# Expert tiles of 128 token rows, two of them worked as one pair, in a two-layer transformer with experts

## The chip, the cores and the metric

The kernel runs on one core of one Trainium2 chip. The metric is the device time of one execution in microseconds. A core has a matrix engine (TensorE, PE in the profile, with its weight loads shown as PEld), a vector engine (VectorE, DVE), a scalar engine (ScalarE, ACT), GpSimd (POOL), and SyncE (SP), which here only issues DMAs. Each engine takes its instructions in program order from its own sequencer, and they meet by semaphores only.

## The reference

Two layers over x of shape (4, 1024, 256). Each layer is attention followed by a mixture of experts, both on a layer norm that is scaled and shifted by a small table computed from a condition, and both added to x through a gate. Of the experts this matters:

```python
gates = softmax(xf @ gw.T + gate_b)              # 4096 tokens, 8 experts
_, top_idx = top_k(gates, 2)                     # two experts for each token
# layer 0, H = 1024
h = silu(xm @ W1.T + b1);  out += mask * (h @ W2.T + b2)
# layer 1, H = 512
h = gelu(z @ W1 + b1);     out = sum over the two experts of w * (h @ W2 + b2)
```

So there are 2 x 4096 = 8192 pairs of a token and an expert, and how many fall to each expert is known only when the kernel runs. Width is 256 before and after the hidden layer.

## The kernel before, in words

Per layer the program runs `project`, `attend`, `out_project` and `moe`, each a block of its own that ends before the next starts. `moe` is five blocks in a row: `moe_input` (norm, gate logits, the token rows as two float16 halves, high and low), `moe_route` (top two, and for each of the 8192 pairs a slot), `moe_weights` (weights as float16 halves; GpSimd scatters the token rows to their slots in the DRAM tensor `xs_d`), `moe_tiles`, and `moe_combine` (GpSimd gathers each token's two result rows from `ys_d` and VectorE adds them to x).

`moe_route` gives each expert a run of whole tiles of `ROWS` = 256 slots, its tokens first and the rest of its last tile empty. The table `owner` (one int32 for each tile, in SBUF) names each tile's expert. The number of tiles is fixed at `XT` = 2 x 4096 / 256 + 7 = 39, which is enough for every possible routing, and all 39 are worked. The routing chain of VectorE (L1575 to L1599) has operations whose width follows `XT` and `M` = 4096 / `ROWS`.

`moe_tiles` loops over the 39 tiles; the body of each hardware loop holds two tiles (`par` 0 and 1). PE's order is `first(j+1)`, `turned(j+2)`, `second(j)`:

- `turned` (L1673) turns the 256 token rows of a tile with 8 transposes of 128 columns into `pt`; VectorE copies them to `xT` in one operation (L1765).
- `first` (L1678 to L1688) reads the tile's expert from `owner` into a register of PE's sequencer (`value_load`, L1678). For each of the NH = H / 128 blocks of the hidden layer (8 in layer 0, 4 in layer 1) it issues 6 matmuls (L1687): 2 blocks of depth times 3 products of high and low halves. The weights `w1[e]` are the stationary operand, and the 256 token columns move. Their address depends on the register. Two blocks m fill one PSUM bank of `ph` and make a group g.
- ScalarE (`hidden`, L1735 in layer 0, L1737 in layer 1) takes one block of 128 x 256 in each operation and applies bias and function, with the expert's bias column addressed by a register of its own.
- VectorE (`tile`, L1771 and L1773) splits each group into high and low halves `hh`.
- `second` (L1693 to L1703) reads the expert again (L1693); for the two halves a of 128 tokens it issues 3 x NH matmuls (L1701) each, with `hh` stationary and `w2[e]` (256 columns, addressed by the register) moving. VectorE (`out`, L1752 to L1761) adds the bias and scales, and SP stores the tile to `ys_d`.

VectorE's order is `tile(j+1)`, `turned(j+2)`, `out(j)`; ScalarE's is `hidden(j)` one after the other; SP's is a load four tiles ahead and then the store of tile j. `first(j+1)` waits for `xT_ready`, that is for the copy L1765 of tile j+1.

In front of the scatter GpSimd fills `xs_d` with zeros during attention (L838, 13 transfers of 768 KB in each layer).

Of the kernel before, what the change touches and what calls it, by code (L numbers as in the profile page):

```python
# [16 lines left out]
P = 128  # L17
# [11 lines left out]
ROWS = 256  # L29
XT = 2 * N_TOK // ROWS + EXPERTS - 1  # L30

# [10 lines left out]
def constants():  # L42
# [13 lines left out]
    out["c_iota"] = np.tile(np.arange(64, dtype=np.float32), (P, 1))  # L56
# [22 lines left out]
class Program:  # L79
# [1392 lines left out]
    def moe_route(self, layer):  # L1472
# [3 lines left out]
        with ExitStack() as ctx:  # L1476
            sb = lambda n, s, t=F32: self.sb(ctx, T + n, s, t)
            sem = lambda n: self.sem(ctx, T + n)
            iota = sb("iota", [P, 64])
# [121 lines left out]
    def moe_tiles(self, layer):  # L1601
# [3 lines left out]
        with ExitStack() as ctx:  # L1605
# [16 lines left out]
            xT = half(2 * 2 * DC * ROWS).rearrange("p (b h c n) -> p b h c n", b=2, h=2, c=DC)  # L1622
            hh = half(2 * NH * 2 * ROWS).rearrange("p (b m h n) -> p b m h n", b=2, m=NH, h=2)
# [9 lines left out]
            with nc.Block() as block:  # L1633
                @block.sync
                def _(sp):
# [4 lines left out]
                    def load(j, par):  # L1640
                        sp.dma_start(xr[:, par, :, :], self.xs_d[layer][bass.ds(j * ROWS, ROWS), :].rearrange("(a p) n -> p a n", p=P)).then_inc(x_in[par], 16)

                    def turn(j, par, more):
# [5 lines left out]
                        sp.dma_start(self.ys_d[bass.ds(j * ROWS, ROWS), :].rearrange("(a p) n -> p a n", p=P), y[:, par, :, :]).then_inc(y_out[par], 16)  # L1649
# [5 lines left out]
                    with sp.Fori(0, (XT - 4) // 2) as r:  # L1655
                        for par in range(2):
                            turn(2 * r + par, par, True)
                    for j in range((XT - 4) // 2 * 2, XT):
                        turn(j, j % 2, j + 4 < XT)
                    for par in range(2):  # L1660
                        sp.wait_ge(y_out[par], 16 * len(range(par, XT, 2)) + 16)

                @block.tensor
                def _(pe):
# [213 lines left out]
```

## Time and profile before

| what | value |
|---|---|
| median of 3 runs | 2801.69 us (2798.85 to 2810.32) |
| profiled execution, its time | 2796.79 us |
| profiled execution, its span | 2794.9 us |
| mean granted clock of TensorE | 0.857 |
| PE busy | 2081.2 us (74%) |
| DVE busy | 1661.0 us (59%) |
| ACT busy | 1221.4 us (44%) |
| POOL busy | 564.4 us (20%) |
| `moe_tiles` of layer 0 | about 865 to 1295 us |
| `moe_tiles` of layer 1 | about 2449 to 2700 us |

The span runs from the first to the last instruction of the core; the time is some 2 us longer. Busy time of PE is a union of matmuls whose ends are modelled, so neighbouring matmuls overlap in it and the distance from one start to the next is the true pace. [...]

### The profile page before, as it was taken

How to read it: one execution, taken by the hardware profiler on the slowest of the kernel's cores; microseconds unless marked ns; L12 is line 12 of the kernel's file. 1: busy time of each engine (PE TensorE's matmuls, PEld its weight loads, DVE VectorE, ACT ScalarE, POOL GpSimd, SP SyncE). 2: the span in 40 equal slices, each digit the busy share in tenths (PEclk: the TensorE clock that was granted, in tenths of full speed). 3: DMA queues.
4: the chain of work that ended last, by engine and by line, in shares of the span. 5: the costliest groups of instructions: out<-in, count | busy, mean ns of one | idle time of the engine just before them, and what ended most of it. 6: DMA issues, size and time to landing. Idle time of an engine off the chain costs nothing. (4 is left out here: it accounts for less than half of the span.)

```text
span 2794.9 us, 54006 instructions
## 1 busy us (share of the span) xinstructions
PE 2081.2 (74%) x16380; PEld 1452.6 (52%) x16381; DVE 1661.0 (59%) x3394; ACT 1221.4 (44%) x2728; POOL 564.4 (20%) x466
## 2 busy tenths in 40 slices
PE   5986999985488999995098499989898432089950
PEld 2764666655476999994044144444443432077740
DVE  3764555547455565664489477767673785145546
ACT  2762555554363444441066166656566442133320
POOL 1552000001480000003657200000000034600026
PEclk8998999996568999997599599999999755599985
DMA  4348655402362111113325834443400013422244
GB/s 142 125 161 159 130 127 127 97 15 76 129 230 68 49 49 49 45 48 126 111 102 187 134 80 88 86 86 74 86 24 14 27 42 114 150 94 82 83 149 145
DMA packets 215953, 273.19 MB, mean 98 GB/s; under 512 B 26180, under 2 KB 163172, under 8 KB 215268
## 3 DMA queue, kind: packets, MB, share of 16 engines
q1 hardware_dynamic: 197796, 216.96, 30.0%
q0 software_dynamic: 17696, 54.02, 5.6%
q8 instruction: 91, 1.49, 0.2%
q14 instruction: 82, 0.67, 0.1%
q10 hardware_dynamic: 288, 0.05, 0.0%
HBM read 157.93 MB, written 112.23 MB: 97 GB/s over the span
## 5 line engine op out<-in xcount | busy, mean ns | idle before, releaser
L765 DVE TENSOR_REDUCE a_mx<-a_pmx 128x1 f32<-128x512 f32 (+5 forms) x928 | 530.3, 620 | 312.0 <-PE a_pmx L680 150.6
L816 ACT ACTIVATE a_probs<-a_pst 128x256 f32<-128x256 f32 (+3 forms) x1344 | 507.3, 434 | 378.7 <-PE a_pst L700 160.3
L675 PE MATMUL a_pmx<-a_Ks,a_Qs 96*128 96x256 bf16 (+3 forms) x1280 | 373.2, 314 | 61.2 <-DMA a_V<-v_d 51.9
L695 PE MATMUL a_pst<-a_Qs,a_Ks 99*128 99x256 bf16 (+3 forms) x1344 | 372.6, 300 | 45.8 <-issue 20.1
L1687 PE MATMUL m_ph<-m_zh,m_w 128*128 128x256 f16 x2808 | 322.8, 274 | 18.4 <-DVE m_zh L1765 18.2
L1701 PE MATMUL m_py<-m_w,m_zh 128*128 x2808 | 319.3, 273 | 0.2 <-issue 0.2
L1687 PEld LDWEIGHTS m_ph<-m_zh,m_w 128*128 x2808 | 273.1, 98 | 59.7 <-issue 25.1
L1701 PEld LDWEIGHTS m_py<-m_w,m_zh 128*128 128x128 f16 x2808 | 268.1, 98 | 35.4 <-issue 0.8
L1824 POOL DMA_INDIRECT m_got<-m_ys_d,m_slot x128 | 127.4, 996 | 767.0 <-issue 766.4
L675 PEld LDWEIGHTS a_pmx<-a_Ks,a_Qs 96*128 96x128 bf16 x1280 | 127.1, 100 | 220.1 <-DVE a_mx L765 121.6
L709 PE MATMUL a_pacc<-a_probs,a_V 128*32 128x256 f32 (+3 forms) x2688 | 238.9, 436 | 0.0
L695 PEld LDWEIGHTS a_pst<-a_Qs,a_Ks 99*128 99x128 bf16 x1344 | 131.2, 98 | 185.9 <-ACT a_probs L816 96.3
L1771 DVE CAST m_zh<-x_res 128x512 f16<-128x512 f32 x234 | 99.5, 425 | 207.4 <-ACT x_res L1737 103.8
L1735 ACT ACTIVATE x_res<-m_ph,m_b,m_s 128x256 f32<-128x256 f32 x312 | 157.2, 561 | 126.3 <-PE m_ph L1687 116.6
L838 POOL DMA_DIRECT2D xs_d<-a_zero x26 | 22.0, 848 | 782.6 <-PE a_pacc L709 782.6
L1773 DVE TENSOR_TENSOR m_zh<-x_res,m_zh 128x512 f16<-128x512 f32 x234 | 162.1, 693 | 8.1
L1102 POOL DMA_INDIRECT xs_d<-m_zh,m_slot x128 | 147.4, 1152 | 39.5 <-issue 39.5
L1673 PE MATMUL m_pt<-ident_h,m_zh 128*128 128x128 f16 x624 | 48.9, 224 | 121.5 <-DMA m_zh<-xs_d 121.5
L700 PE MATMUL a_pst<-window,ident_bf 128*128 128x256 bf16 (+1 forms) x576 | 132.6, 258 | 0.0
L557 PE MATMUL p_pqk<-p_hT,p_w 128*128 128x512 f32 x256 | 126.3, 617 | 0.0
L680 PE MATMUL a_pmx<-window,ident_bf 128*128 128x256 bf16 (+1 forms) x512 | 123.9, 273 | 0.0
L526 PE MATMUL p_ptr<-ident,p_xn 128*128 128x128 f32 x128 | 28.3, 306 | 125.5 <-DVE p_xn L446 125.0
(213 smaller groups left out, 3299.6 us busy)
## 6 DMA issues: line engine op xcount, KB each, us to landing
parts_d<-p_part SPq DMA_DIRECT2D x64, 384.0 KB, 3.3
a_Qs<-parts_d SPq DMA_DIRECT2D x192, 128.0 KB, 5.3
a_Ks<-parts_d SPq DMA_DIRECT2D x192, 128.0 KB, 6.5
xs_d<-a_zero POOLq DMA_DIRECT2D x26, 768.0 KB, 6.2
m_zh<-xs_d SPq DMA_DIRECT2D x78, 256.0 KB, 2.7
m_ys_d<-x_res SPq DMA_DIRECT2D x78, 256.0 KB, 2.2
v_d<-p_vt SPq DMA_DIRECT2D x16, 1024.0 KB, 4.5
a_V<-v_d SPq DMA_DIRECT2D x32, 512.0 KB, 8.1
```

What stands on the lines that cost most here:

```text
L675: mm = nc.tensor.matmul(pmx[:, u % NB, o:o + cols], Qs[par][0:KROWS, h, i * P:(i + 1) * P], Ks[par][0:KROWS, h, ks[0] * P:ks[0] * P + cols ...
L695: mm = nc.tensor.matmul(out[:, q0:q1], Ks[par][:, h, j * P:(j + 1) * P], Qs[par][:, h, g0:g1], start=True, stop=not masked, skip_group_che ...
L700: mm = nc.tensor.matmul(out[:, q0:q1], self.ident_bf[:, :], mask[:, 1, m0:m0 + q1 - q0], start=False, stop=True, skip_group_check=True)
L709: mm = nc.tensor.matmul(pacc[32 * h:32 * h + 32, q0:q1], V4[par][:, j, h, :], probs[:, (par * NV + v) % 2, h, q0:q1], start=(k == 0), stop ...
L765: nc.vector.tensor_reduce(mx[:, part, hs[0]:hs[0] + len(hs), i], src, AX.X, ALU.max).then_inc(m_done, 1)
L816: nc.scalar.activation(probs[:, (hg * NV + v) % 2, h, q0:q1], pst[:, u % NB, q0:q1], ACT.Exp, scale=HD ** -0.5).then_inc(exp_done, 1)
L1102: pool.indirect_dma_start(self.xs_d[layer][:, :], bass.IndirectOffsetOnAxis(ap=self.slot[:, k, t:t + 1], axis=0), self.zh[:, t, :, :].rear ...
L1687: mm = nc.tensor.matmul(ph[:, (G * par + g) % 4, q * ROWS:(q + 1) * ROWS], self.w1[:, bass.ds(e, 1), c, wp, m * P:(m + 1) * P].rearrange(" ...
L1701: mm = nc.tensor.matmul(py[:, a, 0:D], hh[:, par, m, hp, a * P:(a + 1) * P], self.w2[:, bass.ds(e, 1), m, wp, :].rearrange("p a n -> p (a ...
L1735: nc.scalar.activation(hf[:, g % 2, q, :], ph[:, (G * par + g) % 4, q * ROWS:(q + 1) * ROWS], func, bias=col(self.b1), scale=col(self.s1)) ...
L1773: nc.vector.tensor_tensor(lo, hf[:, g % 2, :, :], hi, ALU.subtract).then_inc(lo_done, 1)
L1824: pool.indirect_dma_start(got[:, t % NG, k, :], None, self.ys_d[:, :], bass.IndirectOffsetOnAxis(ap=self.slot[:, k, t:t + 1], axis=0)).the ...
```

## The change

`ROWS` becomes 128 and `XT` becomes 2 x 4096 / 128 + 8 = 72 tiles, each with an expert of its own in `owner`. The new `XP` = 36 counts pairs of tiles and `PROWS` = 256 the rows of a pair. The loops of all engines run over the 36 pairs, in the buffers, transfers and semaphore counts that a tile of 256 had. `turned`, the copy L1765 and VectorE's `tile` are the same for a pair as they were for a tile. In `first` each block m now has 12 matmuls of 128 columns instead of 6 of 256, six for each half a with that half's expert, and both experts are loaded at its head. In `second` each half a loads its own expert. ScalarE does two operations of 128 x 128 for each block m, VectorE's `out` loads an expert for each half. In the routing `M` becomes 32 and `XT` 72, and the zero fill has 12 transfers in each layer.

```diff
-ROWS = 256
-XT = 2 * N_TOK // ROWS + EXPERTS - 1
+ROWS = 128
+XT = 2 * N_TOK // ROWS + EXPERTS
+XP = XT // 2
+PROWS = 2 * ROWS
...
                     def first(j, par):
-                        e = nc.tensor.value_load(self.owner[0:1, bass.ds(j, 1)], min_val=0, max_val=EXPERTS - 1)
+                        es = [nc.tensor.value_load(self.owner[0:1, bass.ds(2 * j + a, 1)], min_val=0, max_val=EXPERTS - 1) for a in range(2)]
                         pe.wait_ge(xT_ready, j + 1)
                         for m in range(NH):
                             g, q = m // 2, m % 2
                             if q == 0:
                                 pe.wait_ge(act_done, NH * j + m + 2)
-                            for c in range(DC):
-                                for i, (wp, xp) in enumerate(PAIRS):
-                                    mm = nc.tensor.matmul(ph[:, (G * par + g) % 4, q * ROWS:(q + 1) * ROWS], self.w1[:, bass.ds(e, 1), c, wp, m * P:(m + 1) * P].rearrange("p a n -> p (a n)"),
-                                                          xT[:, par, xp, c, :], start=(c == 0 and i == 0), stop=(c == DC - 1 and i == 2), skip_group_check=True)
+                            for a, e in enumerate(es):
+                                o = (2 * q + a) * ROWS
+                                for c in range(DC):
+                                    for i, (wp, xp) in enumerate(PAIRS):
+                                        mm = nc.tensor.matmul(ph[:, (G * par + g) % 4, o:o + ROWS], self.w1[:, bass.ds(e, 1), c, wp, m * P:(m + 1) * P].rearrange("p a n -> p (a n)"),
+                                                              xT[:, par, xp, c, a * ROWS:(a + 1) * ROWS], start=(c == 0 and i == 0), stop=(c == DC - 1 and i == 2), skip_group_check=True)
                             mm.then_inc(h_done, 1)
...
                     def second(j, par):
-                        e = nc.tensor.value_load(self.owner[0:1, bass.ds(j, 1)], min_val=0, max_val=EXPERTS - 1)
                         for a in range(2):
-
+                            e = nc.tensor.value_load(self.owner[0:1, bass.ds(2 * j + a, 1)], min_val=0, max_val=EXPERTS - 1)
                             pe.wait_ge(y_taken, 2 * j + a + 1)
...
-                        e = nc.scalar.value_load(self.owner[0:1, bass.ds(j, 1)], min_val=0, max_val=EXPERTS - 1)
+                        es = [nc.scalar.value_load(self.owner[0:1, bass.ds(2 * j + a, 1)], min_val=0, max_val=EXPERTS - 1) for a in range(2)]
...
+                            for a, e in enumerate(es):
+                                col = lambda v: v[:, bass.ds(e, 1), m:m + 1].rearrange("p a m -> p (a m)")
+                                o = (2 * q + a) * ROWS
+                                dst, src = hf[:, g % 2, q, a * ROWS:(a + 1) * ROWS], ph[:, (G * par + g) % 4, o:o + ROWS]
+                                if layer == 0:
+                                    ac = nc.scalar.activation(dst, src, func, bias=col(self.b1), scale=col(self.s1))
+                                else:
+                                    ac = nc.scalar.activation(dst, src, func, bias=col(self.b1))
+                            ac.then_inc(act_done, 1)
...
-                    with pe.Fori(0, (XT - 2) // 2) as r:
+                    with pe.Fori(0, (XP - 2) // 2) as r:
```

## Rows read from the trace of the kernel before

**Rows 1.** Windows view, the two stretches of expert tiles (start:end, busy us, clock, DMA share, GB/s).

```profile
865.00:1295.00 430.00, 428.99 (x4056) 385.22 (x4056) 258.70 (x506) 181.56 (x331) 0.00 (x0) 0.99 0.15 46
2449.00:2700.00 251.00, 231.74 (x2184) 196.81 (x2184) 136.89 (x273) 87.80 (x175) 0.00 (x0) 0.99 0.25 79
```

**Rows 2.** Timeline of PE in layer 0: start, us, engine, line, shapes, count.

```profile
865.62 1.89 PE L1673 MATMUL m_pt<-ident_h,m_zh 128*128 128x128 f16 x16 [10.92 <-DMA m_zh<-xs_d]
...
1213.25 5.40 PE L1687 MATMUL m_ph<-m_zh,m_w 128*128 128x256 f16 x48
1218.49 0.61 PE L1673 MATMUL m_pt<-ident_h,m_zh 128*128 128x128 f16 x8
1218.94 5.40 PE L1701 MATMUL m_py<-m_w,m_zh 128*128 x48
1224.18 5.40 PE L1687 MATMUL m_ph<-m_zh,m_w 128*128 128x256 f16 x48
```

**Rows 3.** Source view of L1687 and L1701, whole span; PEldq is PE's sequencer.

```profile
L1687 PE MATMUL m_ph<-m_zh,m_w x2808: 272/273/421, 867.6 to 2693.4; 128*128 128x256 f16 x188
L1687 PEldq FUSED_REGOPS  x1872: 46/46/51, 867.5 to 2692.7; - x188
...
L1701 PEldq FUSED_REGOPS  x936: 46/46/51, 879.8 to 2697.4; - x188
```

**Rows 4.** Source view of L1687, one `first` of layer 0, 1212.2 to 1217 us.

```profile
L1687 PEldq FUSED_REGOPS  x32: 46/46/51, 1212.3 to 1216.5; - x32
```

**Rows 5.** Source view of L1701, one `second` of layer 0, 1207.5 to 1213 us.

```profile
L1701 PE MATMUL m_py<-m_w,m_zh x46: 272/272/273, 1208.0 to 1212.9; 128*128 x46
L1701 PEldq FUSED_REGOPS  x15: 46/46/51, 1207.6 to 1209.7; - x15
```

**Rows 6.** Source view of L1687, one `first` of layer 1, 2506.4 to 2508.7 us.

```profile
L1687 PEldq FUSED_REGOPS  x16: 46/46/46, 2506.5 to 2508.5; - x16
```

**Rows 7.** Source view of L1678 and L1684, the head of that `first` in layer 0.

```profile
L1678 PEldq FUSED_REGOPS  x2: 42/96/151, 1211.3 to 1211.8; - x2
L1678 PEldq TENSOR_LOAD <-m_owner x1: 309/309/309, 1211.4 to 1211.4; - x1
L1678 PEldq SEQ_ASSERT  x1: 18/18/18, 1212.0 to 1212.0; - x1
...
L1684 PEldq FUSED_REGOPS  x1: 42/42/42, 1212.2 to 1212.2; - x1
```

**Rows 8.** Source view of L1693, the head of the `second` behind it.

```profile
L1693 PEldq TENSOR_LOAD <-m_owner x1: 301/301/301, 1217.4 to 1217.4; - x1
```

**Rows 9.** Timeline of layer 1 around one table load; [idle before <-releaser].

```profile
2499.74 2.79 PE L1687 MATMUL m_ph<-m_zh,m_w 128*128 128x256 f16 x24
...
2501.41 1.28 ACT L1737 ACT_TABLE_LOAD   x1 [3.70 <-PE m_ph L1687]
...
2502.71 1.57 ACT L1737 ACTIVATE x_res<-m_ph,m_b 128x256 f32<-128x256 f32 x4
...
2503.58 0.43 DVE L1771 CAST m_zh<-x_res 128x512 f16<-128x512 f32 x1 [3.26 <-ACT x_res L1737]
...
2505.71 0.68 DVE L1765 COPY m_zh<-m_pt 128x1024 f16<-128x1024 f16 x1
...
2506.64 2.79 PE L1687 MATMUL m_ph<-m_zh,m_w 128*128 128x256 f16 x24 [1.02 <-DVE m_zh L1765]
```

**Rows 10.** Lines by form, ACT: count | busy us, mean ns | idle before.

```profile
L1735 ACT ACTIVATE x_res<-m_ph,m_b,m_s 128x256 f32<-128x256 f32 x312 | 157.2, 561 | 126.3 <-PE m_ph L1687 116.6 <-DVE m_zh L1773 8.6
...
L1737 ACT ACTIVATE x_res<-m_ph,m_b 128x256 f32<-128x256 f32 x156 | 63.4, 473 | 86.3 <-PE m_ph L1687 85.2 <-DVE m_zh L1773 0.8
...
L816 ACT ACTIVATE a_probs<-a_pst 128x256 f32<-128x256 f32 x512 | 170.4, 385 | 142.2 <-PE a_pst L700 108.4 <-PE a_pst L697 32.2
...
L816 ACT ACTIVATE a_probs<-a_pst 128x128 f32<-128x128 f32 x320 | 75.2, 277 | 85.1 <-PE a_pst L700 52.0 <-PE a_pst L697 30.4
```

**Rows 11.** Source view of L1597, the routing's largest operation.

```profile
L1597 DVE TENSOR_TENSOR m_work<-m_e_incl,m_iota x2: 444/444/445, 735.9 to 2348.2; 128x273 f32<-128x273 f32 x2
```

More of the change, by code:

```diff
@@ L55, in constants @@
     out["c_window"] = np.stack([np.concatenate([prev, diag], 1), np.concatenate([diag.T, prev.T], 1)], 1).astype(np.float32)
-    out["c_iota"] = np.tile(np.arange(64, dtype=np.float32), (P, 1))
+    out["c_iota"] = np.tile(np.arange(XT, dtype=np.float32), (P, 1))
     out["c_before"] = (r[:, None] < r[None, :]).astype(np.float32)
@@ L1478, in moe_route @@
             sem = lambda n: self.sem(ctx, T + n)
-            iota = sb("iota", [P, 64])
+            iota = sb("iota", [P, XT])
             low = sb("low", [P, P])
@@ L1640, in load @@
                     def load(j, par):
-                        sp.dma_start(xr[:, par, :, :], self.xs_d[layer][bass.ds(j * ROWS, ROWS), :].rearrange("(a p) n -> p a n", p=P)).then_inc(x_in[par], 16)
+                        sp.dma_start(xr[:, par, :, :], self.xs_d[layer][bass.ds(j * PROWS, PROWS), :].rearrange("(a p) n -> p a n", p=P)).then_inc(x_in[par], 16)
                     def turn(j, par, more):
@@ L1654, in _ @@
                         load(j, j % 2)
-                    with sp.Fori(0, (XT - 4) // 2) as r:
+                    with sp.Fori(0, (XP - 4) // 2) as r:
                         for par in range(2):
                             turn(2 * r + par, par, True)
-                    for j in range((XT - 4) // 2 * 2, XT):
-                        turn(j, j % 2, j + 4 < XT)
+                    for j in range((XP - 4) // 2 * 2, XP):
+                        turn(j, j % 2, j + 4 < XP)
                     for par in range(2):
-                        sp.wait_ge(y_out[par], 16 * len(range(par, XT, 2)) + 16)
+                        sp.wait_ge(y_out[par], 16 * len(range(par, XP, 2)) + 16)
                 @block.tensor
@@ L1713, in _ @@
                             second(j, par)
-                    for j in range((XT - 2) // 2 * 2, XT):
-                        if j + 1 < XT:
+                    for j in range((XP - 2) // 2 * 2, XP):
+                        if j + 1 < XP:
                             first(j + 1, (j + 1) % 2)
-                        if j + 2 < XT:
+                        if j + 2 < XP:
                             turned(j + 2, j % 2, 16 * (j // 2) + 32)
@@ L1732, in hidden @@
                                 act.wait_ge(lo_done, G * j + g + 1)
-                            col = lambda a: a[:, bass.ds(e, 1), m:m + 1].rearrange("p a m -> p (a m)")
-                            if layer == 0:
-                                nc.scalar.activation(hf[:, g % 2, q, :], ph[:, (G * par + g) % 4, q * ROWS:(q + 1) * ROWS], func, bias=col(self.b1), scale=col(self.s1)).then_inc(act_done, 1)
-                            else:
-                                nc.scalar.activation(hf[:, g % 2, q, :], ph[:, (G * par + g) % 4, q * ROWS:(q + 1) * ROWS], func, bias=col(self.b1)).then_inc(act_done, 1)
-                    with act.Fori(0, XT // 2) as r:
+                            for a, e in enumerate(es):
[7 more added lines that the diff above has]
+                            ac.then_inc(act_done, 1)
+                    with act.Fori(0, XP // 2) as r:
                         for par in range(2):
                             hidden(2 * r + par, par)
-                    for j in range(XT // 2 * 2, XT):
+                    for j in range(XP // 2 * 2, XP):
                         hidden(j, j % 2)
@@ L1777, in _ @@
                     tile(0, 0)
-                    with dve.Fori(0, (XT - 2) // 2) as r:
+                    with dve.Fori(0, (XP - 2) // 2) as r:
                         for par in range(2):
@@ L1782, in _ @@
                             out(2 * r + par, par, 16 * r + 16)
-                    for j in range((XT - 2) // 2 * 2, XT):
-                        if j + 1 < XT:
+                    for j in range((XP - 2) // 2 * 2, XP):
+                        if j + 1 < XP:
                             tile(j + 1, (j + 1) % 2)
-                        if j + 2 < XT:
+                        if j + 2 < XP:
                             turned(j + 2, j % 2)
```

8 lines of the change are left out of this document (4 added, 4 removed).

## Prediction, written before the changed kernel ran

> **What bounds the kernel now.** I read the windows view first, and of it the two stretches in which the expert tiles run, because only they change in kind [rows 1]. In the first, layer 0, PE is busy for 429 of 430 us; in the second, layer 1, for 232 of 251. [...]
>
> The timeline of PE shows the pace in layer 0 [rows 2]. One tile runs from 1213.25 to 1224.18 us: 10.93 us, the same for all 39. Of it `first` has 48 matmuls of 256 columns in 5.24 us (109 ns from start to start), `turned` 8 of 128 columns in 0.45 us (56 ns), and `second` again 48 in 5.24 us. Nothing lies between them. So 39 x 10.93 = 426.3 us go by columns streamed.
>
> In layer 1 two tiles take 12.76 us: one tile, from 2499.74 to 2506.64, takes 6.90 us [rows 9], the next 5.86 us (24 + 8 + 24 matmuls are 2.62 + 0.45 + 2.62 = 5.7 us by the paces above). The longer one has a stall of 1.02 us that the copy L1765 releases. The chain behind it is first group, table load of ACT (1.28 us), four ACT operations, VectorE's two groups, copy. That makes 6.38 us for a tile, 39 x 6.38 = 248.8 us.
>
> Last the source views, for what busy time leaves out: PE's own sequencer. Because the weights' address depends on the expert, the sequencer computes it: 1872 register operations on L1687 for 2808 matmuls, two for every three, and 936 on L1701, one for every three [rows 3]. They are 46 ns long, but they come much further apart. In a `first` of layer 0, 32 of them run from 1212.3 to 1216.5 with three computed waits between: 4.2 us over 31 steps, less 3 x 0.1 for the waits (the step from the wait's operation at 1212.2 to the first address at 1212.3 [rows 4, 7]), is 126 ns each. In a `first` of layer 1, 16 in 2.0 us with one wait: 127 ns [rows 6]. There PE had just been idle [rows 9], so its queue was not full: this is the sequencer's own pace, matmuls and loads between them included. In a `second` of layer 0, 15 in 2.1 us with three waits: 129 ns, and they all lie in the half a=0, which ends near 1210; the half a=1 reuses its addresses [rows 5]. So today a `first` of 48 matmuls costs the sequencer about 4.3 us and PE 5.24 us. The sequencer is ahead, but by less than a fifth.
>
> **The change part by part.**
>
> *Fewer tiles.* 39 tiles become 36 pairs with as many rows each. At today's pace that is 3 x 10.93 + 3 x 6.38 = 51.9 us less.
>
> *Columns.* A `first` of a pair in layer 0 has 96 matmuls of 128 columns. At the 56 ns of the transposes [rows 2] PE needs 5.34 us, 0.1 more than now; in layer 1, 48 need 2.67 us. `turned` and `second` stream the same columns. PE alone would take 11.03 us for a pair in layer 0. The row has only 8 in a row, with fixed addresses; 0.61/8 = 76 ns is the most it allows, if nothing overlapped. So 5.3 to 7.3 us; I take 5.34, the distance from start to start.
>
> [...]
>
> *Address arithmetic of `first`.* Half a has the expert of tile 2j+a, so each address is now needed for two experts: 64 register operations in layer 0, 32 in layer 1. With the waits as they are, the sequencer needs 4.3 + 32 x 0.127 = 8.4 us in layer 0, and 2.13 + 16 x 0.127 = 4.2 us in layer 1 [rows 4, 6]. PE would need 5.34 and 2.67. What hid the arithmetic was the 109 ns that each matmul took; with 56 ns three matmuls cover 167 ns, and two register operations take 254. So PE waits for its sequencer, matmul by matmul.
>
> *Address arithmetic of `second`.* The half a=1 can't reuse the addresses of a=0. Register operations go from 16 to 32 in layer 0 and from 8 to 16 in layer 1, at 129 ns [rows 5]. With 4 and 2 computed waits: 32 x 0.129 + 0.4 = 4.5 us, and 16 x 0.129 + 0.2 = 2.3 us.
>
> *Value loads.* The head of `first` runs from 1211.3 (register operation) over the load of 0.31 us and the check at 1212.0 to the first address at 1212.3: 1.0 us, of which 0.75 is the load with what belongs to it [rows 4, 7]. A second load makes it 1.75 us. `second` has one such head now [rows 8], 0.9 us with its wait, and two afterwards: 1.75 us. Until now the sequencer had them in the time it was ahead. When it is the bound they cost their full length, 1.5 us more for a pair than for a tile.
>
> *The sum for a pair, by the sequencer.* Layer 0: first 1.75 + 8.4, transposes 0.3 (16 instructions and a wait), second 1.75 + 4.5, loop branch 0.15 (half of 0.3 for two pairs, an estimate: three register steps): 16.85 us. Layer 1: first 1.75 + 4.2, 0.3, second 1.75 + 2.3, 0.15: 10.45 us. PE's columns in it are 11.0 and 5.8 us. Parts in which PE is the slower (half a `second` of layer 0 has 2.1 us of register operations and 2.6 of columns) only fill the queue for the next head, so they add nothing.
>
> 36 x 16.85 = 607 us against 426: +180. 36 x 10.45 = 376 us against 249: +127. Together +307 us; the fewer tiles are already in it.
>
> *ScalarE.* Layer 0 takes 16 operations of 128 columns for a pair instead of 8 of 256. An ACT operation from PSUM falls by 108 ns from 256 to 128 columns (385 to 277) [rows 10]. Four of layer 1 in a row take 1.57 us [rows 9] with the last lasting 473 ns [rows 10], 366 ns from start to start, which becomes about 258; layer 0 by the same steps from 561 - 107 = 454 to 346. A pair in layer 0 is 16 x 0.35 = 5.6 us plus half a table load, far under 16.85; in layer 1 8 x 0.26 = 2.1 us. Bounds: at the present 366 and 454 ns it would be 2.9 and 7.3 us, still hidden. Its second value load is hidden too, as are VectorE's. Without that cover (PE at 56 ns) layer 1 would feel it: rival 1.
>
> *The chain in layer 1.* From a `first` to the next, through table load and copy, it needs at most 6.90 us now; with 8 smaller ACT operations and a first group that comes at 2.1 instead of 1.3 us, 6.90 + 0.8 + 0.3 = 8.0 us. Less than 10.45, so the stall of 1.02 us goes, and what is late next is the sequencer.
>
> *Routing, loads, fill.* L1597 goes from 273 to 504 elements at about 1 ns each [rows 11], its reduction too, two others from 128 to 256: under 0.8 us a layer on the path, +1 us in all (0 to 2). SP's transfers are as many for a pair as for a tile. One zero transfer of 768 KB less lies beside attention: nothing.
>
> Against the profiled execution's own 2796.8 us (span 2794.9 and 1.9 around it) this makes 2796.8 + 307 + 1 = 3105 us. The median of the runs shown is 4.9 us above the profiled one, 0.2%, which I leave inside the range. Predicted: 3105 us.
>
> **The rivals.**
>
> *1. The sequencer keeps ahead and the change brings what its tile count says (faster).* One mechanism: the number of register operations doesn't grow with the second expert, or they run under the matmuls at less than 83 ns (167/2). Then layer 0 is bound by columns, 36 x 11.03 = 397 us, 29 less. In layer 1 the chain through ACT and the copy decides: 7.40 us with a table load (0.2 later first group, 0.3 for ACT), 6.56 without (5.86 + 0.4 of columns + 0.3), 36 x 6.98 = 251 us, 2 more. 2796.8 - 29 + 2 + 1 = 2771 us. At 63 ns for a matmul, a third of the way to the upper bound, layer 0 would be level and the whole about 2805. For it: PE is at 100% and its sequencer is nowhere in the busy rows. Against: the steps of 127 ns were the same behind an idle PE [rows 6, 9] as in mid-stream [rows 4]. It decides if the steps fall under 83 ns.
>
> *2. The pair of load and matmul has a floor of its own (slower, less so).* With the address arithmetic hidden, a floor for load and matmul can only be put between 56 and 109 ns (a matmul of 256 columns [rows 2]); in the middle, 83 ns, it gives 13.6 us in layer 0 (96 x 0.083 + 5.7) and 7.7 in layer 1 (the mean of 6.90 + 0.7 + 0.3 and 5.86 + 1.4 + 0.3): 490 + 277, that is +92, 2890 us. [...] Nothing in the rows shows such a floor.
>
> *3. The sequencer bounds, and the clock falls too (slower still).* A starved PE streams 11.0 of 16.85 us in layer 0 (66%) and 5.8 of 10.45 in layer 1 (56%). [...] For it: layer 0 has no holes now [rows 1] and would get one of about 1 us at each of three heads in every pair. Against: holes of 1.02 us every 12.8 us in layer 1 leave the clock at 0.99 [rows 1, 9].
>
> **How the numbers follow.** Forecast 0.83, rival 1 0.05, rival 2 0.04, rival 3 0.08. The forecast's own range: register steps of 120 to 135 ns (128 x 36 of them are 64 + 32 + 32 + 16 = 144 for a pair of each layer, 5184 in all, so 8 ns are 41 us) and value loads of 0.6 to 0.9 us (288 of them, 43 us either way), together some 60 us to each side: 3040 to 3165. The range reaches a little into rival 3, to 3200, and to 3030 below. 0.5% is 14 us, about what a measurement of this kernel tells from no change. Faster by more: 0.04 (rival 1 without its upper end); within: 0.01; slower: 0.95.
>
> **What would show it.** In the stretches of expert tiles: PE's register operations twice as many for a pair on L1687's and L1701's successors (3456 and 1728 in all) and still 124 to 130 ns apart; matmul starts in `first` near 90 ns on average instead of 56; idle time of PE before `first` and `second` put down to "issue" and not to DVE or DMA; stretches of some 610 and 378 us; clock at 0.99; DVE's stall row on L1765 gone. Matmuls at 56 ns in `first`, or a stretch of layer 0 under 430 us, would prove the forecast wrong; a pair of 13 to 14 us with the sequencer ahead would be rival 2.

## The result, and the profile after

| | before | after |
|---|---|---|
| median of 4 runs, us | 2800.94 (2798.85 to 2810.32) | 3074.43 (3070.13 to 3075.96) |
| ratio | | 1.0964, 95% interval 1.0947 to 1.0981 |
| span of the profiled execution | 2794.9 | 3074.1 |
| layer 0: stretch of expert tiles, period | 429.1, 10.93 a tile | 593.1, 16.45 a pair |
| layer 1: stretch of expert tiles, period | 250.3, 6.38 a tile | 358.6, 9.95 a pair |
| everything else | 2115.6 | 2122.4 |

9.6% slower, 273 us; 3105 was predicted, 31 us (1.0%) too much. A period is the distance from one `first` to the next, in the middle of a stretch; a stretch goes from the first transpose to the end of the last matmul. The span grew by 279.2 us: 164.0 in the stretch of layer 0, 108.3 in that of layer 1 and 6.8 in all the rest. In the kernels below the rest took 2111 to 2130 us although nothing in it was edited, so 7 us there are no finding.

First the windows of the two stretches, answering to [rows 1], with the same columns: start:end, length, busy us of PE, its weight loads, DVE, ACT and POOL, clock, DMA share, GB/s.

```profile
874.00:1468.00 594.00, 526.75 (x5472) 420.17 (x5472) 243.65 (x467) 237.96 (x594) 0.00 (x0) 0.99 0.10 31
2619.00:2978.00 359.00, 281.61 (x2880) 219.50 (x2880) 127.80 (x252) 103.43 (x306) 0.00 (x0) 0.97 0.16 51
```

PE was busy for 429 of 430 us in layer 0 and is so for 527 of 594. That still looks nearly full, and it misleads: a matmul of `first` is listed as busy for 227 ns (median, in the source view below), while the next starts 87 ns behind it and could start 56 ns behind it (experiment 1), so the short waits between them don't show. The streaming work of a pair is 11.0 of 16.45 us (experiment 2 has a period of 11.05). DVE, ACT and DMA are emptier than before. The clock is 0.99 as before in layer 0 and 0.97 against 0.99 in layer 1.

The timeline of PE in layer 0, answering to [rows 2]: start, length, line, shapes, count, idle time ahead and who ended it.

```profile
937.49 8.52 PE L1691 MATMUL m_ph<-m_zh,m_w 128*128 128x128 f16 x96 [0.95 <-issue]
945.85 0.61 PE L1675 MATMUL m_pt<-ident_h,m_zh 128*128 128x128 f16 x8
946.72 2.79 PE L1704 MATMUL m_py<-m_w,m_zh 128*128 x24 [0.25 <-issue]
949.78 2.79 PE L1704 MATMUL m_py<-m_w,m_zh 128*128 x24 [0.27 <-issue]
953.97 8.53 PE L1691 MATMUL m_ph<-m_zh,m_w 128*128 128x128 f16 x96 [1.40 <-issue]
962.40 0.62 PE L1675 MATMUL m_pt<-ident_h,m_zh 128*128 128x128 f16 x8
963.47 2.79 PE L1704 MATMUL m_py<-m_w,m_zh 128*128 x24 [0.46 <-DVE m_zh L1780]
966.67 2.79 PE L1704 MATMUL m_py<-m_w,m_zh 128*128 x24 [0.40 <-issue]
```

The 96 matmuls of `first` start over 8.36 us, 87 ns apart, though they carry 5.3 us of columns. The 8 transposes between them and `second` still come at 56 ns. Ahead of each part that begins with a value load PE stands idle, and the releaser is mostly "issue": nothing that the profile shows. The row at 963.47 names VectorE instead, as do half of the pairs of layer 0 (18 times, 8.0 us in all). That looks like a coincidence in time: the first address of this part comes at 963.37, 0.1 us ahead of PE as at the other heads, and the sequencer has no pause before it. In layer 1 it is the same picture. VectorE's copy ended a stall of 1.02 us there in every second tile before [rows 9]; now it ends one wait of 0.5 us, at the start of the stretch:

```profile
2767.51 4.29 PE L1691 MATMUL m_ph<-m_zh,m_w 128*128 128x128 f16 x48 [1.67 <-issue]
2771.68 0.62 PE L1675 MATMUL m_pt<-ident_h,m_zh 128*128 128x128 f16 x8
2772.75 1.48 PE L1704 MATMUL m_py<-m_w,m_zh 128*128 x12 [0.45 <-issue]
2774.74 1.48 PE L1704 MATMUL m_py<-m_w,m_zh 128*128 x12 [0.50 <-issue]
2777.45 4.27 PE L1691 MATMUL m_ph<-m_zh,m_w 128*128 128x128 f16 x48 [1.24 <-issue]
```

What stands behind "issue" shows in the source views, where PEldq, PE's sequencer, has rows of its own (count, ns min/median/max, first and last start). Over the whole span, answering to [rows 3]:

```profile
L1691 PEld LDWEIGHTS m_ph<-m_zh,m_w x5184: 95/96/152, 876.7 to 2969.8; 128*128 x200
L1691 PE MATMUL m_ph<-m_zh,m_w x5184: 219/227/314, 876.7 to 2969.8; 128*128 128x128 f16 x200
L1691 PEldq FUSED_REGOPS  x3456: 46/46/56, 876.6 to 2969.7; - x192
...
  issue: 201.1, 143
```

The 201.1 us count the idle time of PE and that of its weight loads. PE alone waits 88.3 us for "issue" ahead of `first` and 41.7 us ahead of `second`.

And of one period of layer 0, line by line in order of time: the addresses of `first` [rows 4], the value loads of `second` [rows 8], its addresses [rows 5], the loop's branch, the value loads of the next `first` [rows 7].

```profile
L1691 PEldq FUSED_REGOPS  x64: 46/46/46, 937.4 to 945.7; - x64
...
L1698 PEldq TENSOR_LOAD <-m_owner x2: 298/300/303, 945.8 to 948.9; - x2
...
L1704 PEldq FUSED_REGOPS  x32: 46/46/46, 946.6 to 951.6; - x32
...
L1711 PEldq ALU_OP  x1: 32/32/32, 951.7 to 951.7; - x1
L1711 PEldq COMPARE_BRANCH  x1: 207/207/207, 951.8 to 951.8; - x1
...
L1680 PEldq TENSOR_LOAD <-m_owner x2: 300/300/300, 952.2 to 953.0; - x2
L1680 PEldq SEQ_ASSERT  x2: 18/18/18, 952.8 to 953.6; - x2
```

From 952.60 to 953.90, where the second load of the next `first` and its check lie, the windows view gives PE and PEld 0.00 us: the sequencer's own work stands in no busy time. The two loads of `second` stand each ahead of the 16 addresses of its half; otherwise each line begins where the one before ends. The sequencer has no pause in these 16.48 us, and the next `first` starts at 953.97, 0.1 us after its first address. The pair behind it takes 16.42 us, again without a pause. The steps in `first` are (8.3 - 0.3)/63 = 127 ns, as in the kernel before.

ScalarE by form, answering to [rows 10] (count | busy us, mean ns | idle before):

```profile
L1741 ACT ACTIVATE x_res<-m_ph,m_b,m_s 128x128 f32<-128x128 f32 x576 | 214.9, 459 | 194.4 <-PE m_ph L1691 191.8 <-DVE m_zh L1780 1.2
L1743 ACT ACTIVATE x_res<-m_ph,m_b 128x128 f32<-128x128 f32 x288 | 80.3, 376 | 135.1 <-PE m_ph L1691 132.4 <-DVE m_zh L1780 2.5
```

Twice as many operations for a pair, 102 and 97 ns shorter each, and it waits for PE.

### The profile page after: what moved, and what is told of

The parts are those of the page before. It is cut to its first block and busy times, and to the rows that moved or that the text cites. A ratio compares the mean times of both kernels' runs of the same rounds, so it can differ in the third digit from the quotient of the medians.

```text
span 3074.1 us, 62237 instructions
## 1 busy us (share of the span) xinstructions
PE 2230.2 (73%) x18492; PEld 1511.7 (49%) x18493; DVE 1639.5 (53%) x3334; ACT 1293.4 (42%) x3122; POOL 564.5 (18%) x464
## 5 line engine op out<-in xcount | busy, mean ns | idle before, releaser
L1691 PE MATMUL m_ph<-m_zh,m_w 128*128 128x128 f16 x5184 | 464.7, 229 | 92.9 <-issue 88.3
L1691 PEld LDWEIGHTS m_ph<-m_zh,m_w 128*128 x5184 | 369.7, 99 | 197.4 <-issue 112.8
L1704 PE MATMUL m_py<-m_w,m_zh 128*128 x2592 | 307.8, 273 | 50.4 <-issue 41.7
L1778 DVE CAST m_zh<-x_res 128x512 f16<-128x512 f32 x216 | 92.1, 426 | 442.2 <-ACT x_res L1741 244.4
L1741 ACT ACTIVATE x_res<-m_ph,m_b,m_s 128x128 f32<-128x128 f32 x576 | 214.9, 459 | 194.4 <-PE m_ph L1691 191.8
L1704 PEld LDWEIGHTS m_py<-m_w,m_zh 128*128 128x128 f16 x2592 | 236.9, 98 | 113.3 <-issue 82.1
L1780 DVE TENSOR_TENSOR m_zh<-x_res,m_zh 128x512 f16<-128x512 f32 x216 | 149.5, 692 | 7.4
L1743 ACT ACTIVATE x_res<-m_ph,m_b 128x128 f32<-128x128 f32 x288 | 80.3, 376 | 135.1 <-PE m_ph L1691 132.4
```

The lines of the kernel that those rows point to most:

```text
L1691: mm = nc.tensor.matmul(ph[:, (G * par + g) % 4, o:o + ROWS], self.w1[:, bass.ds(e, 1), c, wp, m * P:(m + 1) * P].rearrange("p a n -> p (a ...
L1704: mm = nc.tensor.matmul(py[:, a, 0:D], hh[:, par, m, hp, a * P:(a + 1) * P], self.w2[:, bass.ds(e, 1), m, wp, :].rearrange("p a n -> p (a ...
L1741: ac = nc.scalar.activation(dst, src, func, bias=col(self.b1), scale=col(self.s1))
L1780: nc.vector.tensor_tensor(lo, hf[:, g % 2, :, :], hi, ALU.subtract).then_inc(lo_done, 1)
```

## The experiments

The theory: PE's sequencer sets the pace, 127 ns for each register operation of an expert's address and about 0.75 us for each value load, while PE needs 56 ns for a load and matmul of 128 columns. The rivals: a floor of 83 ns for that pair itself; ScalarE with its doubled operations; the clock. The diffs are against the kernel after unless they say otherwise, and cut to what matters. Ratios are against the kernel before in every case.

### 1. One expert for both halves

The matmuls, their sizes and the operations of every other engine stay; PE takes both halves with the expert of tile 2j, so half of the address arithmetic and of the loads goes.

```diff
-    es = [nc.tensor.value_load(self.owner[0:1, bass.ds(2 * j + a, 1)], ...) for a in range(2)]
+    es = [nc.tensor.value_load(self.owner[0:1, bass.ds(2 * j, 1)], ...)] * 2
...
+    e = nc.tensor.value_load(self.owner[0:1, bass.ds(2 * j, 1)], ...)
     for a in range(2):
-        e = nc.tensor.value_load(self.owner[0:1, bass.ds(2 * j + a, 1)], ...)
```

> The changed kernel, but PE reads one expert for a pair (that of its first half) and uses it for both halves, in first and second; the result is wrong for pairs of two experts, all engines but PE are unchanged. Matmuls, columns and their sizes stay as in the changed kernel; only register operations go back to 32 and 16 for a pair of layer 0 (16 and 8 in layer 1), and value loads from four to two. Theory (PE's sequencer bounds by its address arithmetic): a pair of layer 0 then costs the sequencer 0.9 + 4.4 + 0.8 + 2.3 + 0.4 = 8.8 us, PE needs 11.0 and sets the pace; layer 1 falls to the chain through ScalarE, 7.0 us. 2765 to 2790 us, faster than before the change. Rival (a pair of weight load and matmul of 128 columns has a floor near 83 ns): 13.6 and 7.7 us, 2890 us. Rival (smaller ScalarE operations or something outside PE): about 3074 us, no change.

Measured: 2775.45 us (2769.75 to 2779.94), ratio 0.9896 (0.9878 to 0.9914); periods 11.09 and 6.79. Its timeline of PE:

```profile
1113.92 5.52 PE L1691 MATMUL m_ph<-m_zh,m_w 128*128 128x128 f16 x96
1119.28 0.61 PE L1675 MATMUL m_pt<-ident_h,m_zh 128*128 128x128 f16 x8
1119.72 5.40 PE L1704 MATMUL m_py<-m_w,m_zh 128*128 x48
```

96 loads and matmuls of 128 columns start in 5.36 us, 56 ns apart, against 8.36 us in the kernel after: the same instructions, the same sizes. So there is no floor of 83 ns here (rival 2 of the prediction falls), and 1.0% faster than before is what the change's tile count would have brought with the sequencer ahead (rival 1 said 2771).

### 2. No expert at all

PE always takes the weights of experts 3 and 5: no loads, no address arithmetic.

```diff
-    es = [nc.tensor.value_load(...) for a in range(2)]
+    es = [3, 5]
...
-    e = nc.tensor.value_load(...)
+    e = (3, 5)[a]
```

> The changed kernel, but PE takes expert 3 for every first half and expert 5 for every second, fixed in the program: no value load and no register operation for an address on PE; the result is wrong. Theory: as the run with one expert, within 5 us, since the sequencer is out of the way in both: 2765 to 2790 us. Rival (floor of load and matmul at 128 columns): 2890 us, since the matmuls are the same. If register operations cost something even when hidden, this run is faster than the one with one expert.

Measured: 2759.67 us (2756.39 to 2763.38), ratio 0.9843 (0.9826 to 0.9859), 5 us under the expected range; periods 11.05 and 6.57. Layer 0 is within 0.04 us a pair of experiment 1: what is left of the arithmetic there is hidden. Layer 1 is 0.22 faster a pair, and the two stretches together are 640.0 us against 648.5 in experiment 1. So the loads and addresses that experiment 1 keeps cost some 8 us in layer 1, where PE waits for others anyhow; which of the two does it was not separated. The other half of the distance lies in stages that neither kernel edits.

### 3. The kernel before, with `first` in halves

The other way round: 39 tiles of 256 rows as before, but `first` with two loads of the same expert and 12 matmuls of 128 columns a block, against the kernel before:

```diff
-    e = nc.tensor.value_load(self.owner[0:1, bass.ds(j, 1)], ...)
+    es = [nc.tensor.value_load(self.owner[0:1, bass.ds(j, 1)], ...) for a in range(2)]
...
-    for c in range(DC):
-        ... ph[:, ..., q * ROWS:(q + 1) * ROWS], ... xT[:, par, xp, c, :]
+    for a, e in enumerate(es):
+        o = (2 * q + a) * P
+        for c in range(DC):
+            ... ph[:, ..., o:o + P], ... xT[:, par, xp, c, a * P:(a + 1) * P]
```

> The kernel before, with one part of the change: first loads its tile's expert twice and does 12 matmuls of 128 columns for each block, six by either register (64 and 32 register operations instead of 32 and 16). Tiles, second and all other engines as before. Theory: the sequencer needs 1.6 + 8.4 + 0.8 + 2.3 + 0.5 = 13.6 us for a tile of layer 0 (+2.7) and 8.3 for one of layer 1 (+1.9): 39 x 4.6 = +179 us, 2975 us (2960 to 2995). Rival (floor of 83 ns for load and matmul): 13.7 and 7.7 us, +156, 2955 us. Rival (ScalarE's smaller operations): no change, 2800.

Measured: 3017.88 us (3012.44 to 3022.07), ratio 1.0766 (1.0748 to 1.0784); periods 14.62 and 8.20. The direction held, the size missed by 43 us, and of the stretches it is layer 0 alone: 14.62 us a tile against 13.6 expected, and 8.20 against 8.3 in layer 1. The source views of this kernel for one `second` of layer 0 show what was left out: its addresses (L1703, half a=0 only), the computed wait at the head of its half a=1 (L1698), and the loop's end behind it (L1710).

```profile
L1703 PEldq FUSED_REGOPS  x16: 46/46/46, 1109.5 to 1111.7; - x16
...
L1698 PEldq ALU_OP  x1: 32/32/32, 1111.8 to 1111.8; - x1
...
L1710 PEldq ALU_OP  x1: 32/32/32, 1112.9 to 1112.9; - x1
L1710 PEldq COMPARE_BRANCH  x1: 207/207/207, 1113.0 to 1113.0; - x1
```

From 1111.8 on the sequencer has no arithmetic to do, only 24 loads and 24 matmuls to hand over, and it is done with that at 1112.9. By then PE has started this much of the 48:

```profile
L1703 PEld LDWEIGHTS m_py<-m_w,m_zh x32: 96/98/99, 1109.6 to 1112.9; 128*128 128x128 f16 x32
L1703 PE MATMUL m_py<-m_w,m_zh x31: 272/273/281, 1109.6 to 1112.9; 128*128 x31
```

33 instructions are handed over and not begun. In the kernel before the number is the same: its next head begins at 1211.3 [rows 7], when 32 loads and 31 matmuls of the `second` of [rows 5] had begun. It is 33 at this place throughout layer 0's loop, in both kernels and in experiments 1 and 5 too. Layer 1 is the counterpart: there the half a=1 has 12 loads and 12 matmuls, 25 instructions are not begun at its end, and the sequencer passes it in 0.15 us (2703.7 to 2703.8).

```profile
L1698 PEldq ALU_OP  x1: 32/32/32, 2703.7 to 2703.7; - x1
...
L1710 PEldq ALU_OP  x1: 32/32/32, 2703.8 to 2703.8; - x1
```

The reading that fits all of it is that the sequencer can lead PE by about 33 instructions and then stands still. In layer 0 of this kernel that takes 1.1 us a tile, 39 x 1.1 = 43 us, the size of the miss. The limit itself was not varied, so its part in the miss is read from the traces, not tested.

### 4. The kernel before, with the loads and addresses of `second` doubled

```diff
-    e = nc.tensor.value_load(self.owner[0:1, bass.ds(j, 1)], ...)
     for a in range(2):
+        e = nc.tensor.value_load(self.owner[0:1, bass.ds(j, 1)], ...)
```

> The kernel before, with the other part of the change on PE: second loads its tile's expert once for each half, so that the second half computes its own addresses (32 and 16 register operations instead of 16 and 8, one more value load). Not a matmul is different. Theory: the sequencer then needs 0.9 + 4.4 + 0.8 + 2.3 + 0.7 + 2.1 + 0.3 = 11.5 us for a tile of layer 0 against PE's 10.93, and 7.0 against 6.4 in layer 1: 39 x 1.2 = +45 us, 2845 us (2825 to 2860). Rivals (floor of 128-column matmuls, ScalarE): no change, 2800 us, since the matmuls are as before.

Measured: 2860.34 us (2853.97 to 2861.14), ratio 1.0198 (1.0181 to 1.0215); periods 11.56 and 7.12. That is 0.3 us above the expected range. With `first` still at 109 ns a matmul, `second`'s part alone costs 2%; experiment 3 did `first`'s alone for 7.7%. PE now waits for "issue" ahead of `first`, 0.24 and 0.56 us in two tiles of layer 0:

```profile
1102.35 5.41 PE L1687 MATMUL m_ph<-m_zh,m_w 128*128 128x256 f16 x48 [0.24 <-issue]
...
1114.00 3.23 PE L1687 MATMUL m_ph<-m_zh,m_w 128*128 128x256 f16 x28 [0.56 <-issue]
```

### 5. Half of the address arithmetic, all of the loads

Of the two weight parts that a block's three products use, only part 0 is taken, so one address serves three matmuls instead of two for three. All value loads, matmuls and their sizes stay. The edit is the same in `first` and in `second`.

```diff
-    for i, (wp, xp) in enumerate(PAIRS):
+    for i, (wp, xp) in enumerate(((0, 0), (0, 1), (0, 0))):
```

> The changed kernel with all its value loads and all its matmuls, but the third of each three products takes the high half of the weights instead of the low one, so three matmuls share one address; the result is wrong. Register operations halve (32 and 16 for first and second in layer 0), every expert register stays. Theory (the number of addresses computed decides): the sequencer needs 1.6 + 4.3 + 0.8 + 1.4 + 0.7 + 1.0 + 0.3 = 10.1 us for a pair of layer 0 and 6.7 in layer 1, under PE's 11.05 and ScalarE's chain of 6.8: 2780 us (2765 to 2805). Rival (the four value loads, or the use of two expert registers as such, are the cost): no or little change, above 3000 us. Rival (floor of load and matmul) fell with the run of one expert.

Measured: 2785.1 us (2780.4 to 2789.22), ratio 0.993 (0.9908 to 0.9951); periods 11.24 and 7.03. Eight value loads for two pairs, as in the kernel after, and yet all but 10 us of experiment 1's gain. The arithmetic alone turns the result: the loads cost their full length, 0.65 us each by experiment 6, in the kernel after, where it has used up the sequencer's lead; here a pair's two loads more than in experiment 1 cost no more than these 10 us over all 72 pairs.

### 6. Loads taken over from `first`

In every second pair `second` uses the two registers that `first` had loaded for the same tiles.

```diff
-    second(j, par)
+    second(j, par, held[1] if par == 1 else None)
```

> The changed kernel; in each loop body second of the second pair takes the two expert registers that first of the same pair loaded, instead of loading them again. Two value loads fewer in every second pair, register operations for addresses as before, the result is right. Theory (the sequencer's time adds up, its loads with it): 2 x 0.75 us less for 34 pairs of both layers: -51 us, 3023 us (3010 to 3040). Rival (only address operations between matmuls cost, the loads lie in time the sequencer is ahead): 3074 us.

Measured: 3022.92 us (3018.16 to 3023.12), ratio 1.0778 (1.0759 to 1.0797); periods 14.77 and 8.44 where the loads are gone, 16.45 and 9.94 where they stay. The pairs without the loads are 1.68 and 1.50 us shorter. Not all of that are the loads. Where the registers are held, the sequencer also makes `second`'s addresses by another operation, in closer steps. The second half's 16 addresses in this kernel, and the same ones in the kernel after:

```profile
L1708 PEldq ALU_OP  x16: 32/32/32, 1133.1 to 1134.9; - x16
...
L1704 PEldq FUSED_REGOPS  x16: 46/46/46, 949.7 to 951.6; - x16
```

15 steps take 1.74 us instead of 1.94, so 32 addresses are 0.4 us cheaper in layer 0 and 16 are 0.2 us cheaper in layer 1. What is left for two loads is 1.3 us in either layer, 0.65 us for a load. The kernel after shows the same: 0.65 us from a load's start at 948.94 to the operation behind its check at 949.58. The loads do stand on the path in full, which decides against the rival, but the number met the forecast partly by luck: it counted 0.75 us for a load and no gain in the addresses.

### 7. ScalarE with whole operations

```diff
-    for a, e in enumerate(es):
-        ... 128 columns, expert of half a
+    ... 256 columns, expert of half 0
```

> The changed kernel with ScalarE as before the change: one operation of 256 columns for each block, by the expert of the first half, one value load for a pair; the result is wrong for pairs of two experts. Theory (PE's sequencer bounds, ScalarE is hidden): 3074 us, within 0.4%, ScalarE's busy time about 70 us less. Rival (ScalarE's doubled count takes part in the time): 3040 us or less.

Measured: 3076.78 us (3073.05 to 3078.21), ratio 1.0971 (1.0953 to 1.099), the kernel after's to 0.1%. ScalarE by form:

```profile
L1740 ACT ACTIVATE x_res<-m_ph,m_b,m_s 128x256 f32<-128x256 f32 x288 | 144.9, 560 | 255.8 <-PE m_ph L1691 254.3 <-DVE m_zh L1779 1.2
L1742 ACT ACTIVATE x_res<-m_ph,m_b 128x256 f32<-128x256 f32 x144 | 60.2, 470 | 147.9 <-PE m_ph L1691 130.8 <-DVE m_zh L1779 16.8
```

It is busy for 205 us instead of 295, and in these rows waits 385 us for PE instead of 324. Its doubled operations cost nothing here.

### 8. Value loads without the check of their bounds

```diff
-    nc.tensor.value_load(self.owner[...], min_val=0, max_val=EXPERTS - 1)
+    nc.values_load(self.owner[...], [mybir.EngineType.PE], min_val=0, max_val=EXPERTS - 1,
+                   skip_runtime_bounds_check_because=...)
```

> The changed kernel with one difference: PE's four value loads for a pair go without their bounds check, that is without one register operation of 151 ns and one assertion. Matmuls and address operations are untouched, the result is right. In the trace of the changed kernel a load with its check takes 0.75 us of the sequencer and one without 0.36. Theory (every nanosecond of PE's sequencer counts): 288 loads x 0.3 to 0.39 us = 85 to 110 us less, 2965 to 2990 us. Rival (only the operations between matmuls count): 3074 us.

Measured: 2992.49 us (2988.5 to 2997.01), ratio 1.0671 (1.0655 to 1.0688), a little outside the expected range: 82 us for 288 loads, 0.28 us each where 0.3 to 0.39 had been expected. The two loads ahead of a `first`, which start 0.8 us apart in the kernel after (952.2 and 953.0), start 0.46 us apart here, with one address step between them:

```profile
L1680 PEldq TENSOR_LOAD <-m_owner x2: 297/298/298, 1100.3 to 1100.8; - x2
```

A load without its check takes 0.36 us of the sequencer, and 0.65 - 0.28 = 0.37 by this and experiment 6.

### 9. Both experts only where they differ

The route to a version that keeps the smaller tile count: with these inputs 35 of the 36 pairs in layer 0 and 32 in layer 1 have one expert for both halves. PE asks and takes the code of before for those.

```diff
-    for m in range(NH):
-        ... 12 matmuls of 128 columns
+    with pe.If(es[0] == es[1]):
+        for m in range(NH):
+            ... 6 matmuls of 256 columns, expert es[0]
+    with pe.Else():
+        for m in range(NH):
+            ... 12 matmuls of 128 columns
```

`second` asks in the same way, and the loads are those of experiment 8.

> The changed kernel with a branch on PE in first and in second: where both halves of a pair have one expert it takes the code with shared addresses (48 matmuls of 256 columns in first, addresses of the first half reused in second), otherwise the code of the change. PE's value loads go without their bounds check. The result is right. With this input 35 of 36 pairs of layer 0 and 32 of 36 of layer 1 have one expert. Theory: the sequencer needs 1.2 + 0.4 + 4.4 and 1.2 + 0.4 + 2.4 + 0.3 = 10.3 us for such a pair of layer 0, PE 10.9; with bubbles 11.1 to 11.5; layer 1 about 6.9 by ScalarE's chain. 2790 us (2765 to 2830), level with the kernel before or a little faster. [...]

Measured: 2792.42 us (2784.49 to 2797.59), ratio 0.9963 (0.9951 to 0.9974). The branches of `first` in the source view of this kernel, over three `first` of layer 0 (66 ns for the test at the head, 169 ns for the jump over the other arm behind it, so 0.5 us for the four branches of a pair), and PE's timeline in layer 1 around a pair with two experts:

```profile
L1682 PEldq COMPARE_BRANCH  x5: 66/66/169, 1103.5 to 1125.8; - x5
```

```profile
2537.26 2.79 PE L1689 MATMUL m_ph<-m_zh,m_w 128*128 128x256 f16 x24 [1.12 <-DVE m_zh L1790]
...
2543.66 2.79 PE L1689 MATMUL m_ph<-m_zh,m_w 128*128 128x256 f16 x24
2546.29 0.61 PE L1675 MATMUL m_pt<-ident_h,m_zh 128*128 128x128 f16 x8
2547.11 2.79 PE L1717 MATMUL m_py<-m_w,m_zh 128*128 x24 [0.21 <-issue]
2551.09 4.26 PE L1702 MATMUL m_ph<-m_zh,m_w 128*128 128x128 f16 x48 [1.19 <-DVE m_zh L1790]
```

In one kernel, at a granted clock of 1.00 in all three `first` of this timeline (windows view), `first` takes 2.6 us in whole columns and 4.2 in halves with two experts. The copy is again what releases every second `first` of layer 1, as it was before the change [rows 9].

In the loop the jumps cost hardly more than that, at most 0.3 us in its first round. Behind the loop of layer 0, where the last pairs have code of their own, one did cost more: the jump out of `first`'s arm at 1268.0 lasted 2.33 us, and PE then stood idle for 2.09 us. Experiment 10 has the same jump at 3.09 us, with PE idle for 2.38. The profile names VectorE for the first of these and "issue" for the second, but in both `second`'s loads stand behind the jump.

```profile
L1682 PEldq COMPARE_BRANCH  x2: 66/1196/2327, 1263.6 to 1268.0; - x2
...
1271.48 10.65 PE L1717 MATMUL m_py<-m_w,m_zh 128*128 x96 [2.09 <-DVE m_zh L1798]
```

A packet of 16 KB in the DMA queue for instructions starts at 1267.8 us in experiment 9 and at 1268.7 in experiment 10. The first is 0.2 us ahead of its jump and the second 0.8 us behind it; what the long jump waits for no run here shows.

### 10. The same, with fewer loads, and the branch on ScalarE too

Experiment 9 with experiment 6's registers, and ScalarE asks as well (one operation of 256 columns for one expert).

```diff
-    second(j, par)
+    second(j, par, held[1] if par == 1 else None)
...
+    with act.If(es[0] == es[1]):
+        blocks([(0, PROWS, es[0])])
+    with act.Else():
+        blocks([(0, ROWS, es[0]), (ROWS, ROWS, es[1])])
```

> The kernel with the branch on PE (2792 us), with two things more: in the second pair of each loop body second takes the expert registers that first loaded, and ScalarE has the same branch, so that a pair of one expert goes in operations of 256 columns. The result is right. Theory: layer 0 loses the bubbles before second and the long first of every body (11.16 to about 11.05 us a pair, -4 to -10 us in all), layer 1 loses 0.3 to 0.4 us a pair in ScalarE's chain and up to 0.4 us in heads (-10 to -18 us): 2772 us (2762 to 2785), 1.1% faster than the kernel before. If ScalarE's branch costs as much as its smaller operations did: 2788 us.

Measured: 2787.7 us (2782.16 to 2789.44), ratio 0.9942 (0.9928 to 0.9956): 0.6% faster than before, but above the expected range and at the 2788 us of its rival. It is the lowest time of a version that still gives each half its own expert, though its interval touches that of experiment 9; the two stretches together are 7.8 us shorter than there (664.0 against 671.8). Its periods are 11.20 and 6.94. Three pairs fewer were worth 52 us at the old pace; 36 x 0.27 = 10 and 36 x 0.56 = 20 us of it go into slower pairs, some 3 into the one pair of layer 0 with two experts (13.9 and 11.9 us for it and the next), and 2.4 into the long jump. That leaves 17, and the stretches are 15 us shorter than before (664.0 against 679.4). Why a pair with one expert still takes 0.3 to 0.6 us longer than a tile before was not tested. In layer 1 the trace shows the sequencer at work without a pause from the wait for the copy (2528.6) to the next `first` (2535.3), with four loads and five branches in it, and PE waits 0.39 us for "issue" inside.

## Why the prediction was right

*Address arithmetic of `first`.* Right in mechanism and size: 8.4 and 4.2 us were forecast, the views show 937.4 to 945.8 and 2767.5 to 2771.7, with 3456 and 1728 register operations in all as counted. Experiment 5 shows it to be the cause: without half of it the kernel is faster than before.

*Value loads.* Right in mechanism, a little high in size. 1.75 us were forecast for the two loads and the wait ahead of `first`, and again for those in `second`. Over the two pairs of a loop body the sequencer's rows give 1.66 and 1.65 us in layer 0, 1.64 and 1.66 in layer 1. The 0.75 us for a load hold one register operation of 0.1 us ahead of it, which only five of the eight loads of a body have; the load alone is 0.65. That they come in full was right (experiment 6).

*Transposes.* Forecast 0.3 us on the sequencer. In one pair of a body nothing lies between the last address of `first` (945.7) and the load of `second` (945.8), in the other one register operation of 0.12 us (962.3): 0.07 us on average, for the 16 instructions hide in the sequencer's pace. This is the largest mis-sized term, 36 x 0.23 in each layer = 17 us.

*Address arithmetic of `second`.* 4.5 and 2.3 us were forecast, 4.4 and 2.1 measured. The first of the computed waits stands in the head already and was counted twice.

*The sum.* 16.85 and 10.45 us were forecast, 16.45 and 9.95 measured: 0.4 x 36 = 14 and 0.5 x 36 = 18 us. Transposes are 0.23 of it in either layer, the heads 0.2, `second`'s addresses 0.1 to 0.2. The loop's branch goes the other way, 0.5 us from 951.7 to 952.2 in every second pair, 0.25 on average instead of 0.15. Together 32 us too much, and the rest of the program came out 6 us higher than forecast: 3105 - 32 + 6 = 3079, against the profiled execution's 3076.0.

*"Parts in which PE is the slower only fill the queue, so they add nothing."* This step was worded too strongly. In the kernel after it holds, because there is no part left in which the sequencer stands still. Experiment 3 has one, half a `second` without arithmetic, and there my same reasoning missed by 43 us: the lead that can be stored is about 33 instructions. Had the change left that half as it was, the prediction would probably have been too fast by about as much.

*Columns.* 56 ns for a load and matmul of 128 columns, taken from eight transposes, held for 96 in a row (experiments 1 and 2). The floor of 83 ns that rival 2 had is not what these runs show: 5.36 us over 96 are 56 ns. The 87 ns of `first` in the kernel after look like a floor near it and aren't one; they go to 56 when the address arithmetic is halved (experiment 5, 5.36 us from 1118.41 to 1123.77).

*ScalarE, the chain in layer 1, the routing.* Hidden as forecast (experiment 7); VectorE's stall at the copy is gone, and comes back as soon as PE is fast (1.12 and 1.19 us in experiment 9). The routing's largest operation went from 444 ns [rows 11] to 683 (L1599 now) for 231 elements more, 1.03 ns for each.

*The clock.* Rival 3's clock does fall, but only for moments and at no cost in time. Two windows in layer 1, two `first` ten microseconds apart (columns as above):

```profile
2827.10:2831.80 4.70, 4.70 (x48) 4.46 (x49) 0.94 (x2) 1.14 (x4) 0.00 (x0) 0.64 0.17 55
2837.05:2841.10 4.05, 4.05 (x48) 3.26 (x48) 0.00 (x0) 1.77 (x3) 0.00 (x0) 1.00 0.19 65
```

In the first the granted clock is 0.64 on average, and 0.50 in each half microsecond from 2828.6 to 2831.6; 48 matmuls take 4.9 us instead of 4.3. Eight such dips lie in the two stretches. Yet the pair with this dip takes 9.95 us from `first` to `first`, and one without, from 2767.51, takes 9.94; the four others like it in layer 1 and the three in layer 0 show no longer pair either. The sequencer sets the pace there too, and the slower matmuls lie under it. The bound for rival 3 is an estimate from the first transposes of the stretch in the kernel before: 111 ns apart [rows 2] at a granted clock of 0.50 (windows view, 865.60 to 867.40), against 56 ns at 1.00 (1218.50 to 1218.94). At that pace PE would need 22 and 11.6 us for a pair, which over 36 pairs of each layer is 230 us more than forecast. Behind idle times of 1 to 1.7 us at every head the granted clock still averages 0.99 and 0.97 over the two stretches.

## What to carry to other kernels

Before splitting matmuls whose addresses depend on a register, count the register operations and value loads that PE's sequencer needs, from PEldq's rows in the source view, and set them beside the time the columns give it; PE's busy share shows neither (527 of 594 us in layer 0 here, with 11.0 of 16.45 us of work), and "issue" is the only name it has. If data-dependent choices mostly agree, test for it once and take the code that shares addresses: a branch (0.07 and 0.17 us here) is far cheaper than the 4 us of arithmetic that it saves in a `first` of layer 0. A lead of the sequencer is a small store, 33 instructions here, and not an average over the loop.

## What the runs showed of the hardware that was not expected

- The lead of PE's sequencer is short: 33 instructions (16 loads, 17 matmuls), the same in the kernel before and in experiments 1, 3 and 5.
- 96 loads and matmuls of 128 columns in a row, each with a load of its own and register addresses, hold 56 ns (experiments 1 and 5).
- Branches on PE's sequencer take 66 to 208 ns in a loop that has gone round once, with two arms of code too (experiments 9 and 10). In the first round and outside the loop some took 0.3 to 0.4 us, and one 2.3 and 3.1 us, with PE idle for 2.1 and 2.4 us behind it.
- The check of a loaded value's bounds is over 40% of its cost: 0.28 us of 0.65 (experiments 6 and 8).
- An address from a register that is kept for a later use came by a 32 ns operation at steps of 0.116 us instead of a 46 ns one at 0.129 (experiment 6, 16 addresses with their matmuls).
